# A two-graph GNN and FFN kernel on eight cores: the layer norm of the first GNN moved behind its projection, masks of eight units by TensorE, and graph B's first FFN in units of 512 tokens

## What was changed

- The first layer norm: x itself is transposed and projected. The mean is taken out of the weights (a centring matrix times `wg0`, two products on TensorE, copied by ScalarE), and the factor 1/std is applied after the projection, by ScalarE for the neighbours' part and by VectorE for the own part.
- TensorE's order at the start: three of the four `project0`, and `project_own` of both graphs, stand ahead of the first gather.
- Graph A's first half (8 units): no `far` by ScalarE. VectorE makes a one-hot of the choice, TensorE turns it, and one bf16 product per unit (`take_out`) adds the mask behind the three up products. Two of the units get one more product that touches the other half of the bank.
- Graph B's first FFN: 8 units of 512 tokens in place of 16 of 256.
- The second up weights are rounded by GpSimd in place of ScalarE. The load of B's first adjacency half goes ahead of the first up weights; the bf16 identity is made by VectorE and not loaded.
- The order of steps on every engine is rewritten around this. In F units, the last ones included, the work per unit stays the same.

```diff
-UNITS = ([("K", g, u, h) for g in range(G) for h in range(HALVES) for u in range(C0N)]
+UNITS = ([("K", A, u, h) for h in range(HALVES) for u in range(C0N)] + [("K", B, u, None) for u in range(C0N)]
          + [("F", g, u, None) for g in range(G) for u in range(C1N)])
+FAR_FIRST = C0N
...
+            load_adj(eng, B, 0)
+            load(eng, later[:, 0:EARLY_N], later_d[:, 0:EARLY_N], early_in)
             load(eng, raw_0up[:, :], w0up_d, w0up_in)
-            load(eng, later[:, 0:EARLY_N], later_d[:, 0:EARLY_N], early_in)
-            load(eng, ident_b, consts_d[:, 0:P], choice_in)
-            load_adj(eng, B, 0)
             load_adj(eng, B, 1)
...
+            def up1_rounded(c):
+                at = slice(c * CUT, (c + 1) * CUT)
+                need("w1up_in", w1up_in, 16)
+                eng.tensor_copy(w1up[0][:, at], raw_up[:, at]).then_inc(w1up_hi, 1)
...
             bias_parts("b21", b21)
+            up1_rounded(0)
             inv_std(1, B, 0)
+            inv_std(1, B, 1)
+            up1_rounded(1)
+            up1_rounded(2)
             inv_std(2, A, 0)
-            inv_std(1, B, 1)
             inv_std(2, A, 1)
+            up1_rounded(3)
...
-                eng.wait_ge(xn_ok[g], l * HALVES + h + 1)
+                if l == 0:
+                    eng.wait_ge(x_in[h][g], 16)
+
+                else:
+                    eng.wait_ge(xn_ok[g], (l - 1) * HALVES + h + 1)
...
+            def centre_near():
+
+                eng.wait_ge(centre_ok, 1)
+                mm(up[1][:, 0:D], centre[:, :], col("wg0", 0, D), start=False, stop=True, skip_group_check=True).then_inc(near_ps, 1)
...
+            def turn_first_choice():
+                need("ident_b_ok", ident_b_ok, 1)
+                eng.wait_ge(first_choice, 1)
+                for t in range(HT):
+                    last = nc.tensor.transpose(spot(A, 0).bitcast(BF16)[:, t * P:(t + 1) * P], sel0_first[:, t, :],
+                                               ident_b)
+                last.then_inc(first_choice_ps, 1)
...
-                three(up[n % 2][:, at], [w[:, u * P:(u + 1) * P] for w in w],
-                      [x[g][:, at] for x in (xt_h, xt_l)], kind == "F", True).then_inc(up_ps, 1)
+                last = three(up[n % 2][:, at], [w[:, u * P:(u + 1) * P] for w in w],
+                             [x[g][:, at] for x in (xt_h, xt_l)], kind == "F" or n < FAR_FIRST, n >= FAR_FIRST)
+                if n >= FAR_FIRST:
+                    last.then_inc(up_ps, 1)
+                elif n >= FAR_FIRST - 2:
+
+                    mm(up[n % 2][:, HALF[1]], warm[:, 0:P], warm[:, 0:HN], start=False, stop=True, skip_group_check=True)
+
+            def take_out(n):
+
+                u, at = UNITS[n][2], part_of(n)[0]
+                need("masks_ok", masks_ok, 1)
+                need("first_choice_ok", first_choice_ok, 1)
+                mm(up[n % 2][:, at], off_w[:, u, :], sel0_t[A][:, at], start=False, stop=True, skip_group_check=True
+                   ).then_inc(up_ps, 1)
...
             keep_warm(13)
             turn(0, A, 0)
+            centre_near()
             turn(0, A, 1)
             project0(A, 0)
+            turn(0, B, 0)
+            centre_own()
             project0(A, 1)
-            project_own(A)
-            gather0(A, 0)
-            turn(0, B, 0)
             turn(0, B, 1)
             project0(B, 0)
+            project_own(A)
+            project_own(B)
+            gather0(A, 0)
+            project0(B, 1)
             gather0(A, 1)
-            project_own(B)
+            gather0(B, 0)
             turn(1, A, 0)
-            project0(B, 1)
             route0(A, 0)
-            gather0(B, 0)
-            turn_choice0(A, 0)
             gather0(B, 1)
             up_products(0)
+            turn_first_choice()
             up_products(1)
             turn(1, A, 1)
+            take_out(0)
             score_weights()
+            take_out(1)
...
             def neighbours(g, h):
                 eng.wait_ge(y_ps[g], h + 1)
-                at = slice(h * HT, (h + 1) * HT)
-                act(vals[g][:, at, 0:D], tiles[g][:, at, 0:D], ACT.Copy).then_inc(ysb_ok[g], 1)
+                eng.wait_ge(rstd_ok[g], h + 1)
+                for t in range(h * HT, (h + 1) * HT):
+                    last = act(vals[g][:, t, 0:D], tiles[g][:, t, 0:D], ACT.Copy, scale=rstd[g][:, t:t + 1])
+                last.then_inc(ysb_ok[g], 1)
...
+                if (g, h) == (A, 0):
+                    S = sel0_first[:, :, :].rearrange("p t (r e) -> p t r e", e=E0)
+                    number, picked_one = rows("number", E0, HT), who0[g][:, at, 0:1]
+                    v.tensor_tensor(S[:, :, 0:3], number.unsqueeze(2).to_broadcast([P, HT, 3, E0]),
+                                    picked_one.unsqueeze(2).to_broadcast([P, HT, 3, E0]), ALU.is_equal)
+                    v.tensor_tensor(S[:, :, 3], number, picked_one.to_broadcast([P, HT, E0]), ALU.not_equal
+                                    ).then_inc(first_choice, 1)
+                else:
+                    v.tensor_copy(who_b[g][:, at], who0[g][:, at, 0]).then_inc(who_ok[g], 1)
...
             layer_stats(0, A, 0)
             layer_stats(0, A, 1)
-            normed(0, A, 0)
-            normed(0, A, 1)
             layer_stats(0, B, 0)
             layer_stats(0, B, 1)
-            normed(0, B, 0)
-            normed(0, B, 1)
             own(A)
+            narrow_identity()
+            own(B)
             aggregated(A, 0)
             layer_stats(1, A, 0)
+            aggregated(A, 1)
+            normed(1, A, 0)
+            layer_stats(1, A, 1)
+            up0_rest(0)
+            lo(1, A, 0)
+            best_one(A, 0)
```

More of the change, by code:

```diff
@@ L42 @@
 HALF = [slice(h * HN, (h + 1) * HN) for h in range(HALVES)]
-UNITS = ([("K", g, u, h) for g in range(G) for h in range(HALVES) for u in range(C0N)]
+UNITS = ([("K", A, u, h) for h in range(HALVES) for u in range(C0N)] + [("K", B, u, None) for u in range(C0N)]
          + [("F", g, u, None) for g in range(G) for u in range(C1N)])
 F_FIRST = [UNITS.index(("F", g, 0, None)) for g in range(G)]
-K_LAST = [[UNITS.index(("K", g, C0N - 1, h)) for h in range(HALVES)] for g in range(G)]
+FAR_FIRST = C0N
+K_LAST = [[UNITS.index(("K", A, C0N - 1, h)) for h in range(HALVES)], [UNITS.index(("K", B, C0N - 1, None))] * HALVES]
 ENDING = len(UNITS) - PER_E1
@@ L190, in build @@
         xt_hi, xt_lo = sems("xt_hi"), sems("xt_lo")
+        centre_ok, near_ps, near_ok, own_ps, own_ok = (
+            sem(n) for n in ("centre_ok", "near_ps", "near_ok", "own_ps", "own_ok"))
         y_ps, ysb_ok, z_ps, z_ok, agg0_ps = sems("y_ps"), sems("ysb_ok"), sems("z_ps"), sems("z_ok"), sems("agg0_ps")
@@ L211, in part_of, with sign_of, spread_of @@
             return (slice(0, N), range(NT)) if h is None else (HALF[h], range(h * HT, (h + 1) * HT))
+        def sign_of(l, g, h):
+            return -1.0 if l == 1 and (g, h) != (A, 0) else 1.0
+        def spread_of(g, h):
+            return h if g == A else HALVES if h is None else h + 1
         def waiter(eng):
@@ L340, in keep_warm @@
                 for i in range(products):
-                    last = mm(up[i % 2][:, :], warm[:, 0:P], warm[:, :], start=True, stop=True)
-                last.then_inc(warm_ps, 1)
+                    mm(up[i % 2][:, :], warm[:, 0:P], warm[:, :], start=True, stop=True)
             def turn(l, g, h):
@@ L409, in up_products @@
                 at = part_of(n)[0]
+                if FAR_FIRST <= n and kind == "K":
+                    need("far_ok", far_ok, n - FAR_FIRST + 1)
+                elif n >= 2:
+                    eng.wait_ge(hid_ok, n - 1)
                 if kind == "K":
-                    need("far_ok", far_ok, n + 1)
-                    need(f"xt_lo{g}", xt_lo[g], h + 1)
+                    need(f"xt_lo{g}", xt_lo[g], HALVES if h is None else h + 1)
                     need("w0up_ok", w0up_ok, u // CUT0_UNITS + 1)
                 else:
-                    eng.wait_ge(hid_ok, n - 1)
                     need(f"xt_lo{g}", xt_lo[g], 2 * HALVES)
@@ L523, in _ @@
             turn(0, A, 0)
+            centre_near()
             turn(0, A, 1)
             project0(A, 0)
+            turn(0, B, 0)
+            centre_own()
             project0(A, 1)
-            project_own(A)
-            gather0(A, 0)
-            turn(0, B, 0)
             turn(0, B, 1)
             project0(B, 0)
+            project_own(A)
+            project_own(B)
+            gather0(A, 0)
+            project0(B, 1)
             gather0(A, 1)
-            project_own(B)
+            gather0(B, 0)
             turn(1, A, 0)
-            project0(B, 1)
             route0(A, 0)
-            gather0(B, 0)
-            turn_choice0(A, 0)
             gather0(B, 1)
             up_products(0)
+            turn_first_choice()
             up_products(1)
             turn(1, A, 1)
+            take_out(0)
             score_weights()
+            take_out(1)
+            route0(A, 1)
```

(225 more changed lines are left out.)

208 lines of the change are left out of this document (93 added, 115 removed).

## What the kernel has to compute

```python
x = x + L0_gnn(layernorm(x), adj)         # relu(concat([xn, adj_norm @ xn]) @ weight + bias)
x = x + L0_ffn(layernorm(x))              # 32 experts of 32 hidden values, the best one only:
    # idx = argmax(xn @ router_w.T + router_b)
    # relu(relu(xn @ W1[idx] + b1[idx]) @ W2[idx] + b2[idx])
x = x + L1_gnn(layernorm(x), adj, mask)   # sigmoid attention on adj, normalised by its sum
x = x + L1_ffn(layernorm(x))              # 8 experts of 256 hidden values, the best two, gelu
```

## Where the time went without the edit

| what | us |
|---|---|
| median of 3 runs | 124.04 (123.44 to 124.89) |
| the profiled execution, its time | 123.84 |
| the profiled execution, its span | 122.1 |
| PE busy, share of the span | 115.3 (94%) |
| DVE busy | 81.2 (67%) |
| ACT busy | 73.6 (60%) |
| POOL busy | 19.8 (16%) |

### Profiler output for the unedited kernel

One profiled execution on the slowest core, in us unless ns is written; L12 is line 12 of the kernel. 1 busy time (PEld: TensorE's weight loads), 2 busy tenths in 40 slices (PEclk: granted clock), 3 DMA queues, 4 the chain that ended last, 5 costly groups with the idle time before them and its releaser, 6 DMA issues.

```text
span 122.1 us, 2466 instructions; the slowest of 8 cores (120.5 to 122.1 us)
## 1 busy us (share of the span) xinstructions
PE 115.3 (94%) x873; PEld 105.2 (86%) x873; DVE 81.2 (67%) x346; ACT 73.6 (60%) x149; POOL 19.8 (16%) x41
## 2 busy tenths in 40 slices
PE   5985999999999999999999999999999999999990
PEld 2355889999999989999989899989898899899990
DVE  0585597997882687798884876976499214173572
ACT  4031324699999999989784997437644645524000
POOL 5242020783040200024130000120030000000000
PEclk9999999999999999999999999999999999999999
DMA  2979999810000000000000000000000010100002
GB/s 67 194 186 318 318 368 341 311 67 0 5 0 3 0 0 5 0 0 3 0 5 0 0 0 0 5 0 0 0 3 3 5 43 0 43 0 0 5 0 86
DMA packets 4572, 7.28 MB, mean 60 GB/s; under 512 B 592, under 2 KB 3920, under 8 KB 4304
## 3 DMA queue, kind: packets, MB, share of 16 engines
q1 hardware_dynamic: 4272, 6.86, 18.3%
q10 hardware_dynamic: 288, 0.26, 0.8%
HBM read 6.60 MB, written 0.52 MB: 58 GB/s over the span
## 4 chain that ended last, share of the span: by engine, by line
PE 83%; DMA 7%; DVE 5%; SPq 1%; issue 1%; ACT 1%; DVEq 0%
PE wide_a L449 12%; PE up L334 10%; PE wide_b L449 10%; PE up L336 9%; PE up L335 9%; DMA adj_a<-in_adj 7%; PE wide_a L433 6%; PE wide_b L433 6%; PE wide_b L378 3%; PE wide_a L493 3%; PE wide_b L493 3%; DVE xs_b L1135 2%; PE wide_a L378 2%; SPq L227 1%; PE wide_a L476 1%
## 5 line engine op out<-in xcount | busy, mean ns | idle before, releaser
L765 ACT ACTIVATE hid<-up,later 128x256 f32<-128x256 f32 (+1 forms) x64 | 36.4, 576 | 17.5 <-PE up L336 17.4
L449 PEld LDWEIGHTS wide_a<-raw_dn,hid 128*128 128x128 f32 x128 | 15.7, 191 | 1.0 <-DVE xs_a L1135 0.2
L449 PE MATMUL wide_a<-raw_dn,hid 128*128 128x128 f32 x128 | 15.9, 275 | 0.0
L1135 DVE SCALAR_TENSOR_TENSOR xs_b<-wide_b,wsel_b,xs_b 128x128 f32<-128x128 f32 x30 | 8.5, 344 | 10.4 <-PE wide_b L449 10.3
L449 PEld LDWEIGHTS wide_b<-raw_dn,hid 128*128 128x128 f32 x120 | 14.3, 192 | 0.5
L449 PE MATMUL wide_b<-raw_dn,hid 128*128 128x128 f32 x120 | 14.4, 275 | 0.0
L280 POOL TENSOR_TENSOR rstd_a<-var_a,half 128x2 f32<-128x2 f32 x8 | 5.7, 711 | 37.3 <-DVE var_a L957 37.2
L1135 DVE SCALAR_TENSOR_TENSOR xs_a<-wide_a,wsel_a,xs_a 128x128 f32<-128x128 f32 x32 | 9.1, 344 | 3.2 <-PE wide_a L449 3.0
L433 PE MATMUL wide_a<-raw_0dn,hid 128*128 128x128 f32 x64 | 10.0, 279 | 0.0
L280 POOL TENSOR_TENSOR rstd_b<-var_b,half 128x2 f32<-128x2 f32 x8 | 5.8, 728 | 22.4 <-DVE var_b L957 22.4
L433 PE MATMUL wide_b<-raw_0dn,hid 128*128 128x128 f32 x64 | 8.8, 276 | 0.0
(11 more groups left out here) (230 smaller groups left out, 251.7 us busy)
## 6 DMA issues: line engine op xcount, KB each, us to landing
adj_a<-in_adj SPq DMA_DIRECT2D x2, 512.0 KB, 9.0
adj_b<-in_adj SPq DMA_DIRECT2D x2, 512.0 KB, 10.3
raw_up<-in_w1up SPq DMA_DIRECT2D x1, 1024.0 KB, 11.7
raw_dn<-in_w1dn SPq DMA_DIRECT2D x1, 1024.0 KB, 14.4
raw_0up<-in_w0up SPq DMA_DIRECT2D x1, 512.0 KB, 10.1
raw_0dn<-in_w0dn SPq DMA_DIRECT2D x1, 512.0 KB, 10.8
later<-in_later SPq DMA_DIRECT2D x1, 471.0 KB, 9.2
first<-in_first ACTq DMA_DIRECT2D x2, 128.0 KB, 3.8
```

The costliest lines, as they stand in the source:

```text
L449: return mm(summed_in(g, u // PER_E1, t), hid[:, n % HELD, at], raw_dn[:, u * D:(u + 1) * D], start=start, stop=stop, skip_group_check=True)
L765: act(hid[:, n % HELD, at], up[n % 2][:, at], func, bias=col(bias, u, u + 1), scale=sign).then_inc(hid_ok, 1)
L1135: last = v.scalar_tensor_tensor(xs[g][:, t], summed_in(g, e, t), wsel[g][:, t, e:e + 1], xs[g][:, t], ALU.mult, ALU.add)
```

## Measured

The edit cost 1.5% of the run time.

| | before | changed |
|---|---|---|
| median of 4 runs | 123.88 us | 125.54 us (125.39 to 127.04) |
| ratio to before | | 1.0147, 95% interval 1.0097 to 1.0196 |
| the profiled execution, time and span | 123.84 and 122.1 us | 125.39 and 123.3 us |

A forecast was written before the change was run, and what follows sets the result against it. TensorE was taken to bound the kernel from the first unit to almost the end. 124.04 - 2.0 (earlier start) + 0.7 (more TensorE work) = 122.7 us, taken as 122.6 for a few small waits going; range 121.0 to 124.8 us.

The forecast's parts named there:

- TensorE sets the pace from the first unit to almost the end: First unit to almost the end: TensorE, busy all of 30 to 40 us, sets the pace; ScalarE's relief alone gains nothing.
- The load pins the first gather near 11.4 us, so work ahead of it is free: Kernel start: the adjacency load, waited for 1.33 us, holds the first gather near 11.4 us; projections move ahead of it.
- The first unit 2.0 us earlier: Kernel start: with transposes and projections moved ahead of the first gather, the first unit begins near 20.9 us, not 22.86.
- Net 0.7 us more work for TensorE: Behind the first unit's start: mask and two additional products add 1.25 us, graph B's fewer, larger passes save 0.5 us.
- GpSimd's roundings should be ready long before: Second up weights: GpSimd's roundings are ready long before the second FFN, and the end is unchanged; no time added.
- The way named for the other side: First FFN: choice-to-mask chain and VectorE's fuller list starve TensorE for 3 us, ending at 125.5 us; slower by over 1%: 0.15.

## Review

### Why the prediction was wrong

The prediction said 122.6 us (121.0 to 124.8); 125.54 was measured, 1.5% slower instead of 1.1% faster.

**Main cause.** In the changed kernel VectorE's list, from the first gather's values to graph B's first normed tile, sets when graph A's first FFN ends. This list became longer, and it starts later.

Longer: on the slowest cores it took 18.3 us (14.0 to 32.3 us) for 16.8 before, and over all eight 17.9 to 18.3 for 16.6 to 17.1, as the aggregation and statistics of graph B's second half, 2.5 us, now stand on it, together with the one-hot and a remainder of the second up weights. Over 14 to 40 us VectorE was busy for 23.6 us, for 21.0 before. That units of 512 tokens for graph B draw this work ahead, because the first of them needs both halves, is read from the code; no run kept the units of 256. So the first unit, which comes 1.6 us sooner behind the first gather, gains nothing: from it to the end of graph A's first FFN 17.8 us pass, for 16.4 before (medians of the cores).

Later: the first gather starts at 11.42 us, for 10.29 before (medians), because graph B's own projection and other products now stand ahead of it on TensorE. From the gather to the end of A's first FFN the eight cores take 27.4 to 27.8 us, for 27.8 to 28.1 before, so nearly all of these 1.13 us are passed on, and that FFN ends 0.9 us later. No run moved the gather alone, so this share is read from the traces.

Four runs bear out that VectorE's list sets the pace. With 1.1 us more put on it there, and nothing more on TensorE's, the time rose by 1.0 us. With the eight mask products issued twice, 0.87 us more for TensorE, it did not rise (125.59 us). Without them, in a kernel that leaves the masking of these units out, it did not fall (125.43 us), and the wait for graph B's normed values grew from 0.3 to 0.7 us. With graph B's norm drawn ahead on VectorE the wait only moved, to graph B's choice, and the time was 125.82 us. TensorE is close behind: in the changed kernel it waits only 0.1 to 0.3 us for graph B's first normed tile, with the masks' 0.87 us in its own list. A kernel with that stretch of VectorE's list made shorter was not tried, nor one in which TensorE takes graph B's first tile later, so how much of the 1.4 us either would give back stays open.

**Second cause.** GpSimd and VectorE held each other up while both worked on the second up weights beside graph A's third norm. GpSimd's power, which makes the norm's 1/std, took 1.07 us instead of 0.69 and the two norm steps 0.87 instead of 0.60, in the middle of a chain that TensorE waits for. With the two weight steps moved away from there the kernel took 124.76 us, 0.8 us less; the same move gave 0.5 and 0.8 us in two kernels without the masks. The 0.2 us that come behind the third layer's first gather have no cause shown. The Trainium skill, SBUF — State Buffer, section "Who interferes with whom", says that the port pair which VectorE and GpSimd share is locked for a whole instruction, that a VectorE operation with two SBUF inputs contends with GpSimd's reads, and that copies and tensor-scalar operations can take the pair too. By that rule the one that starts second waits until the first ends, and the trace agrees in direction, not wholly in size: VectorE's remainder (two SBUF inputs) ran from 41.45 to 42.14 us and the power began at 41.62, so a full wait would be 0.52 us, where the power grew by 0.38; the rounding ended 0.53 us after the norm steps began, and they grew by 0.27.

Point by point:

- *"TensorE sets the pace from the first unit to almost the end", so that what counts is when the units begin and how much TensorE work follows*: the step that failed. It was read from a busy time of 10.00 us in 10. In the kernel before that was true, and VectorE was near behind: on the slowest core graph B's first normed tile was ready at 30.3 us and TensorE took it at 30.5. The change made VectorE's way to that tile 1.1 us longer on the median core and 1.5 on the slowest, and the limit changed hands.
- *"The load pins the first gather near 11.4 us, so work ahead of it is free"*: this failed too. It was read from the slowest core, which waited 1.33 us for the adjacency. On the median core the first gather stood right behind TensorE's queue at 10.29 us, and the work drawn ahead of it moved it to 11.42; on the slowest core it moved from 11.37 to 11.92, right behind the queue although the load was there.
- *"The first unit 2.0 us earlier"*: 1.1 us on the slowest core, 0.5 us on the median one. The way from the gather to the first unit was forecast well, 9.5 us where 9.82 were measured; what was missed is that the gather itself came later.
- *"Net 0.7 us more work for TensorE"*: too small. Eight masks of 0.11 us and the two products that touch the other half of the bank add 1.1 us, and four passes for the centring 0.45 us more, which the sum left out. The larger units of graph B were to give back 0.5 us with a slower first pass; the spacing of starts gives 0.35 us for the up products of a half unit and 0.70 for one of 512 tokens, so sixteen of the first are only 0.1 us above eight of the second. Net about 1.4 us. The experiments say that the masks' part of it is not what the time hung on.
- *"GpSimd's roundings should be ready long before"*: they were ready, but their price was paid by the neighbour, 0.5 to 0.8 us.
- *The way named for the other side*, by which the chain of choice and masks and VectorE's fuller list beside GpSimd's roundings starve TensorE for 3 us in the first FFN and the time ends at 125.5 us: right in naming VectorE's list and the roundings. But graph A's first FFN took 1.4 us longer and not 3, no wait of the changed kernel was for the choice or its masks, and the rest lay in the later gather and in the third layer's norm. That the time agrees to 0.1 us is luck.

### What to carry to other kernels

Before a larger tile is taken for the full engine, add up what all other engines must have finished before the first large tile can start: the need for both halves can draw work ahead, even where the total stays the same. A wait for a load on the slowest core does not make the work ahead of it free: look at the other cores, and at how soon the queue itself would become the limit. When the busiest engine is at 100%, ask for the slack of the next one at each handover; a tile ready 0.2 us before it is used is no slack. And work given to GpSimd is not free when VectorE stands in a chain: look at what runs beside it, and keep bulk steps on weights away from the short steps of a norm.

### What the runs showed of the hardware

- The change to the up products looks dear and is not: in the trace of the kernel before, the first of them takes 0.20 us to the next start (256 columns) where the ones behind it take 0.12, but it begins only 0.03 us after a product of 128 columns that otherwise holds 0.11. So halving the number of such changes gave nothing back, and a product of 512 columns (0.23 us) costs as much as two of 256 (0.12 each).
- The same GpSimd step varies by its neighbour alone: the power over 128 x 2 values took 0.69 us alone and 1.07 us beside a 128 x 512 VectorE subtraction from SBUF; the rounding of 128 x 512 values 0.60 us beside the norm steps, which grew from 0.60 to 0.87 us, and 1.00 us beside such a subtraction.
- When a wait was filled or its cause reordered, it came back at a later handover: with another order on TensorE around the third layer, waits of 0.44 and 0.32 us near 43 and 45 us became one of 1.4 us that ended at 56.6 us, with the time 0.2 us higher (125.75 us); with graph B's norm drawn ahead on VectorE, TensorE waited 0.7 us for graph B's choice instead of 0.3 us for that norm.
